# Four attention stages: denominators as a ninth value column, division with queries on partitions, one dense output projection

## What was changed

The values tile becomes 32 columns for each head: 8 values, a ninth column of ones (in c1, of abundances), and 23 zeros. The product of a sequence is now sixteen matmuls of 128 columns, one for each head, in four rounds of four array column groups; a round is issued as soon as its probabilities are there, in slots 4 to 7 for the first sequence and 9 to 12 for the second. ScalarE copies the 128x512 result to SBUF, four transposes bring queries to partitions, VectorE takes the reciprocal of 128x16 denominators and multiplies 128x128, and one more transpose, one copy and one dense matmul give the projection. One PSUM bank ("post") serves these steps in turn; the projection no longer uses the two shared banks.

```diff
-    uses = [("xnT", 0), ("y0", 3), ("q", 0), ("k", 0), ("v", 0)]
+    uses = [("xnT", 0), ("q", 0), ("k", 0), ("v", 0)]
...
-        wo, bo = sb("wo", [128, 4, EMB]), sb("bo", [128, EMB])
+        wo, bo = sb("wo", [128, EMB]), sb("bo", [128, EMB])
...
-        v_raw, v_sb = sb("v_raw", [128, 2, G, EMB]), sb("v", [128, 2, G, EMB])
+        v_raw, v_ext = sb("v_raw", [128, 2, G, EMB]), sb("v_ext", [128, 2, G, HEADS, 32])
...
-        AT = {"pe_y0": 1, "pe_values1": 1, "pe_qk": 3, "pe_v": 5, "pe_values0": 7, "pe_y1": 8,
-              "act_high": 3, "act_recip1": 3, "act_rstd": 6, "act_recip0": 8,
-              "dve_y0": 1, "dve_low": 3, "dve_attend1": 5, "dve_stats": 5, "dve_v": 6, "dve_norm": 7, "dve_y1": 9, "dve_attend0": 9}
+        AT = {"act_high": 3, "act_rstd": 6, "dve_low": 3, "dve_stats": 5, "dve_v": 6, "dve_norm": 7}
         if linear:
-            AT.update({"pe_values1": 2, "act_high": 4, "dve_low": 5})
+            AT.update({"act_high": 4, "dve_low": 5})
+
+        def values_slot(n):
+
+            return n + 4 if n < 4 else n + 5
...
+                pool.memset(v_ext[:], 0.0).then_inc(ones_made, 1)
+                pool.wait_ge(ones_made, 1)
+                pool.memset(v_ext[:, :, :, :, HD:HD + 1], 1.0).then_inc(ones_made, 1)
...
                             a = const["abundance"][:keys, t.ds(G)].unsqueeze(2)
-                            pool.tensor_tensor(v_sb[:keys, r], v_raw[:keys, r], a.broadcast_to([keys, G, EMB]), ALU.mult)
-                            pool.tensor_tensor(den_w[:keys, r], const["ones"][:keys, 0:32].unsqueeze(1).broadcast_to([keys, G, 32]),
-                                               a.broadcast_to([keys, G, 32]), ALU.mult).then_inc(v_ready, 1)
+                            for b in range(G):
+                                a_b = const["abundance"][:keys, t.ds1(G, b)]
+                                pool.tensor_tensor(values_in[:, b], raw_in[:, b], a_b.unsqueeze(2).broadcast_to([keys, HEADS, HD]), ALU.mult)
+                            pool.tensor_copy(v_ext[:keys, r, :, :, HD], a.broadcast_to([keys, G, HEADS])).then_inc(v_ready, 1)
                         else:
-                            pool.tensor_copy(v_sb[:keys, r], v_raw[:keys, r]).then_inc(v_ready, 1)
+                            for b in range(G):
+                                last = pool.tensor_copy(values_in[:, b], raw_in[:, b])
+                            last.then_inc(v_ready, 1)
...
-                def recip_of(s, b):
-
-                    act.wait_ge(values_mm, s.count(8, 4 * b + 4))
-                    need(act, recip_ready, s.count(2, b - 1))
-                    act.activation(logden[:, b, :], den_ps[:], ACT.Ln, bias=const["eps_den" if linear else "zero"][:]).then_inc(logden_ready, 1)
-                    act.wait_ge(logden_ready, s.count(2, b + 1))
-                    need(act, attended_ready, s.count(2, b - 1))
-                    act.activation(recip[:, b, :], logden[:, b, :], ACT.Exp, scale=-1.0).then_inc(recip_ready, 1)
+                def take_out(s, b):
+
+                    act.wait_ge(values_mm, s.count(32, 16 * b + 16))
+                    need(act, out_mm, s.count(2, b - 1))
+                    src, dst = out_ps[:], outT[:, b, :]
+                    if scrambled:
+                        src, dst = src.rearrange("p (g f r) -> p g f r", g=4, f=16), dst.rearrange("p (g r f) -> p g f r", g=4, f=16)
+                    act.activation(dst, src, ACT.Copy).then_inc(outT_ready, 1)
...
+                def normalise_out(s, b):
+                    dve.wait_ge(out_mm, s.count(2, b + 1))
+                    out = post[:].rearrange("p (h c) -> p h c", h=HEADS)
+                    total = out[:, :, HD]
+                    if linear:
+                        dve.tensor_scalar(den[:, b, :], total, const["eps_den"][:], None, ALU.add).then_inc(den_ready, 1)
+                        dve.wait_ge(den_ready, s.count(2, b + 1))
+                        total = den[:, b, :]
+                    dve.reciprocal(recip[:, b, :], total).then_inc(recip_ready, 1)
+                    dve.wait_ge(recip_ready, s.count(2, b + 1))
+                    need(dve, attT_mm, s.count(2, b - 1))
+                    dve.tensor_tensor(attended[:, b, :].rearrange("p (h d) -> p h d", h=HEADS), out[:, :, 0:HD],
+                                      recip[:, b, :].unsqueeze(2).broadcast_to([128, HEADS, HD]), ALU.mult).then_inc(attended_ready, 1)
+
+                def take_attended(s, b):
+                    dve.wait_ge(attT_mm, s.count(2, b + 1))
+                    need(dve, y_mm, s.count(2, b - 1))
+                    dve.tensor_copy(attendedT[:, b, :], post[:, 0:SEQ]).then_inc(attT_ready, 1)
...
-                    dve.tensor_tensor(row_block(s, b), misc[pos[f"y{b}"] % 2][:, 0:EMB], row_block(s, b), ALU.add).then_inc(y_added, 1)
-
-                def attend(s, b):
-                    dve.wait_ge(recip_ready, s.count(2, b + 1))
-                    need(dve, y_mm, s.count(2, b - 1))
-                    def view(tile, order):
-                        return tile.rearrange(f"p (j {order}) -> p j f r", j=4, f=16) if scrambled else tile
-
-
-                    dve.tensor_tensor(view(attended[:, b, :], "r f"), view(out_ps[:], "f r"), view(recip[:, b, :], "f r"), ALU.mult).then_inc(attended_ready, 1)
+                    dve.tensor_tensor(row_block(s, b), post[:, 0:EMB], row_block(s, b), ALU.add).then_inc(y_added, 1)
...
-                        if slot == AT["dve_y0"] and live(D):
+                        if slot == 0 and live(D):
+                            normalise_out(D, 0)
+                        if slot == 1 and live(D):
+                            take_attended(D, 0)
+                        if slot == 3 and live(D):
                             add_y(D, 0)
...
+                        if slot == 5 and live(D):
+                            normalise_out(D, 1)
+                        if slot == 6 and live(D):
+                            take_attended(D, 1)
...
+                        if slot == 8 and live(D):
                             add_y(D, 1)
...
-                def project_out(s, b, t):
-
+                def transpose_out(s, b):
+
+                    pe.wait_ge(outT_ready, s.count(2, b + 1))
+                    need(pe, y_added, s.count(2, b))
+                    for g in range(4):
+                        last = pe.transpose(post[:, g * 128:(g + 1) * 128], outT[:, b, g * SEQ:(g + 1) * SEQ], const["ident"][:])
+                    last.then_inc(out_mm, 1)
+
+                def transpose_attended(s, b):
                     pe.wait_ge(attended_ready, s.count(2, b + 1))
-                    take_bank(f"y{b}", t)
-                    for j in range(4):
-                        last = pe.matmul(misc[pos[f"y{b}"] % 2][:, 0:EMB], attended[:, b, j * SEQ:(j + 1) * SEQ], wo[:, j, :], start=(j == 0), stop=(j == 3))
-                    last.then_inc(y_mm, 1)
+                    pe.transpose(post[:, 0:SEQ], attended[:, b, :], const["ident"][:]).then_inc(attT_mm, 1)
+
+                def project_out(s, b):
+                    pe.wait_ge(attT_ready, s.count(2, b + 1))
+                    pe.matmul(post[:, 0:EMB], attendedT[:, b, :], wo[:], start=True, stop=True).then_inc(y_mm, 1)
...
-                def values(s, b):
-
-                    if b == 0:
+                def values(s, n):
+
+                    b, g = divmod(n, 4)
+                    if n == 0:
                         pe.wait_ge(v_ready, s.count(1, 1))
-
-                    need(pe, attended_ready, s.count(2, b))
-                    need(pe, logden_ready, s.count(2, b))
-                    pe.wait_ge(probs_ready, s.count(8, 4 * b + 4))
-                    for g in range(4):
-                        rows_g = slice(32 * g, 32 * g + 32)
-                        pe.matmul(out_ps[rows_g, :], v_sb[:keys, s.ring, b, rows_g], probs[:keys, 4 * b + g, :], start=True, stop=True, tile_position=(0, 32 * g))
-                    for g in range(4):
-                        rows_g = slice(32 * g, 32 * g + 32)
-                        ones = den_w[:keys, s.ring, b, :] if weighted else const["ones"][:keys, 0:32]
-                        pe.matmul(den_ps[rows_g, :], ones, probs[:keys, 4 * b + g, :], start=True, stop=True, tile_position=(0, 32 * g)).then_inc(values_mm, 1)
+                    if g == 0:
+                        need(pe, outT_ready, s.count(2, b))
+                    pe.wait_ge(probs_ready, s.count(8, n + 1))
+                    for j in range(4):
+                        pe.matmul(out_ps[32 * j:32 * j + 32, g * SEQ:(g + 1) * SEQ], v_ext[:keys, s.ring, b, 4 * g + j, :], probs[:keys, n, j * SEQ:(j + 1) * SEQ],
+                                  start=True, stop=True, tile_position=(0, 32 * j)).then_inc(values_mm, 1)
...
+                        if slot == 9 and live(C):
+                            transpose_out(C, 0)
+                        for n in range(8):
+                            if slot == values_slot(n) and live(C):
```

(93 more changed lines are left out.)

## The computation

```python
# x: 64 sequences of 128 tokens of 128 numbers; ctx: 64 x 120 x 128; 16 heads of 8
x = x + L0_attn(layernorm(x))        # stage a0: linear attention, elu+1 features, causal mask
x = x + L0_xattn(layernorm(x), ctx)  # stage c0: softmax over 120 context tokens
x = x + L0_ffn(layernorm(x))         # stage f0: 16 experts, top 2
x = x + L1_attn(layernorm(x))        # stage a1: softmax, heads by a plain reshape ("scrambled")
x = x + L1_xattn(layernorm(x), ctx)  # stage c1: softmax weighted by each key's abundance
x = x + L1_ffn(layernorm(x))         # stage f1: 8 experts, top 2
# in each attention, for each head h:
#   out[q, h, :] = sum_k p[q, k] v[k, h, :] / sum_k p[q, k]   (a0: + 1e-6 below the line)
#   y = out.reshape(T, 128) @ Wo.T + bo
```

## Baseline

| | |
|---|---|
| device time, median (lowest to highest) of 3 | 3527.8 us (3527.04 to 3528.35) |
| profiled execution: its time, its span | 3526.27 us, 3524.6 us |
| mean granted TensorE clock | 0.92 |
| busy: TensorE / VectorE / ScalarE / GpSimd | 84% / 61% / 53% / 27% |

### Its profile

One profiled execution on the slowest core, in us unless ns is written; L12 is line 12 of the kernel. 1 busy time (PEld: TensorE's weight loads), 2 busy tenths in 40 slices (PEclk: granted clock), 3 DMA queues, 4 the chain that ended last, 5 costly groups with the idle time before them and its releaser, 6 DMA issues. The chain is left out here.

```text
span 3524.6 us, 63975 instructions
## 1 busy us (share of the span) xinstructions
PE 2950.4 (84%) x17280; PEld 1668.6 (47%) x17280; DVE 2158.7 (61%) x5015; ACT 1858.7 (53%) x3702; POOL 962.5 (27%) x1530
## 2 busy tenths in 40 slices
PE   4778868999859999999578878876999959999997
PEld 2444435555412222222144444443555538888886
DVE  4776746666456666666455656554666646666664
ACT  2433426666548888888444545453666643333332
POOL 4333323333210000000265655552344310000000
PEclk9999979999969999999788888887999979999999
DMA  4434333334246556666254454442343420000001
GB/s 92 61 56 60 54 57 84 84 83 86 56 94 120 118 118 118 117 118 126 51 66 61 62 61 61 60 57 60 84 89 86 87 58 1 1 0 0 0 0 49
DMA packets 240144, 237.58 MB, mean 67 GB/s; under 512 B 154189, under 2 KB 208463, under 8 KB 235699
## 3 DMA queue, kind: packets, MB, share of 16 engines
q1 hardware_dynamic: 197555, 170.54, 26.1%
q0 software_dynamic: 42496, 65.92, 10.9%
HBM read 85.43 MB, written 8.39 MB: 27 GB/s over the span
## 5 line engine op out<-in xcount | busy, mean ns | idle before, releaser
L994 ACT ACTIVATE f_act_out<-f_hid 128x512 f32<-128x512 f32 x1024 | 528.8, 611 | 129.9 <-PE f_hid L1172 129.0
L447 ACT ACTIVATE c_probs<-c_bank 120x512 f32<-120x512 f32 x512 | 288.7, 590 | 300.1 <-PE c_bank L757 296.6
L587 DVE TENSOR_REDUCE c_negmax<-c_bank 128x4 f32<-128x480 f32 x512 | 317.8, 649 | 140.8 <-PE c_bank L744 140.6
L1378 ACT ACTIVATE f_silu<-f_bank 128x512 f32<-128x512 f32 x256 | 151.7, 598 | 350.6 <-PE f_bank L1505 350.4
L1048 DVE SCALAR_TENSOR_TENSOR f_prod<-f_exp,f_b,f_spread 128x512 f32<-128x512 f32 x256 | 188.8, 750 | 202.7 <-PE f_exp L1180 187.0
L1180 PE MATMUL f_exp<-f_act_out,f_w 128*32 128x512 f32 x2048 | 292.3, 645 | 1.1 <-ACT f_act_out L994 1.0
L587 DVE TENSOR_REDUCE a_negmax<-a_bank 128x4 f32<-128x512 f32 x256 | 169.8, 684 | 197.5 <-PE a_bank L744 196.3
L1172 PE MATMUL f_hid<-f_h_stack,f_w 50*128 50x512 f32 x1024 | 240.5, 502 | 55.5 <-ACT f_act_out L994 55.1
L757 PE MATMUL a_bank<-stacks_q_blocks,stacks_k_stack 96*128 96x512 f32 (+1 forms) x512 | 244.9, 490 | 41.2 <-DVE a_probs L602 32.5
L744 PE MATMUL c_bank<-stacks_k_blocks,stacks_q_hi 128*128 128x480 f32 x512 | 235.6, 462 | 50.9 <-DMA stacks_k_blocks<-c_k_parts 34.5
L334 POOL DMA_DIRECT2D a_k_placed<-a_k_parts x256 | 186.6, 736 | 267.0 <-DVE a_k_parts L545 267.0
(11 more groups left out here) (220 smaller groups left out, 5851.3 us busy)
## 6 DMA issues: line engine op xcount, KB each, us to landing
f_spread<-f_scratch SPq DMA_DIRECT2D x256, 256.0 KB, 8.3
stacks_k_stack<-c_k_parts POOLq DMA_DIRECT2D x192, 120.0 KB, 3.2
stacks_q_blocks<-a_q_parts SPq DMA_DIRECT2D x512, 32.0 KB
stacks_q_blocks<-c_q_parts SPq DMA_DIRECT2D x512, 32.0 KB
stacks_k_stack<-a_k_parts POOLq DMA_DIRECT2D x96, 128.0 KB, 4.2
f_h_stack<-f_h_parts SPq DMA_DIRECT2D x96, 128.0 KB, 13.8
stacks_q_blocks<-a_q_parts POOLq DMA_DIRECT2D x256, 32.0 KB, 4.5
stacks_q_hi<-c_q_parts SPq DMA_DIRECT2D x64, 128.0 KB
```

The lines of the kernel that those rows point to most:

```text
L447: act.activation(probs[:keys, n, :], scoreT_ps[n % 2][:keys, :], ACT.Exp, scale=scale).then_inc(probs_ready, 1)
L587: dve.tensor_reduce(out=negmax[:, B.ring, :].rearrange("p (j q) -> p j q", j=4)[:, :, g * G + b], in_=score_ps[n % 2][:, 0:4 * keys].rearr ...
L994: act.activation(act_out[:, k % 16, :], hid_ps[:, k % HID_BANKS, :], ACT.Gelu).then_inc(act_ready, 1)
```

## On the chip

Change in run time: +1.4%.

The changed kernel takes 3574.95 us, median of four runs (3572.86 to 3585.19), against 3527.65 us before; the ratio is 1.014, with a 95% interval from 1.012 to 1.0159. It is slower by 1.4%, where 3398 us and a gain were forecast, and the time lies above the forecast range.

A forecast was written before the change was run, and what follows sets the result against it. TensorE was taken to bound c0 and c1, TensorE and VectorE in turn a0, and a step's loop a1. Gains of 40 us in c0 and c1, 45 in a0 and 45 in a1 sum to 130 us: 3398 us, range 3310 to 3490.

The forecast's parts named there:

- Less TensorE work in c0 and c1, 0.8 us a step: In c0 and c1, dropped denominator matmuls and cheaper short value passes save TensorE 0.4 us a sequence, 0.8 us a step.
- After new waits, 0.6 us a step remain: In c0 and c1, new waits cut the 0.8 us saved to 0.6 us a step, 20 us a stage, 40 us for both.
- Spread rounds fill the idle time of a0, 1.4 us a step: In a0, spread rounds fill most of TensorE's 1.55 us and VectorE's 1.48 us idle: 1.4 us a step, 45 us.
- A shorter stretch from scores to query projection in a1, 1.4 us a step: In a1's loop, three rounds, a transpose and a dense matmul replace padded projection and values lump: 1.4 us a step, 45 us.
- The rival named, short passes at 85 ns: Passes with loads cost 85 ns, not 45: c0 and c1 lose 115 us, kernel near 3600 us; chance of slower 0.11.

## Looking back

### Why the prediction was wrong

In what follows a0 and c0 are the self- and cross-attention of the first layer, a1 and c1 those of the second; a step is two sequences, and each stage has 32.

**The main cause.** The change asks ScalarE for one copy of a finished 128x512 block of values in place of ln and exp, and puts that copy where the old ones stood, behind other work of its slot. TensorE's next round of values and its transposes both need it; in c0 and c1 TensorE waits for it twice a step. ScalarE's copy ended 145.5 us of TensorE's idle time in the four attentions; with the copy moved to the front of its slot and nothing else changed, the kernel took 3422.92 us instead of 3574.95, a gain of 2.9% on the kernel before (ratio 0.9715), or 105 of the 130 us forecast, though not where they were forecast: a0 stayed 14 us slower than before. The Trainium skill (TensorE: Matmul & The Clock Gate, the table at its head) says that ScalarE's queue is strictly first in, first out; the trace agrees, the copy runs at 308.17 us only behind the feature map that starts at 307.90, though the last matmuls of its block start at 305.31.

**A second way out, and so a second part of the cause.** The change also spreads the values product into short rounds between other matmuls. With the copy left late and only the four rounds of a sequence issued together, the kernel took 3435.05 us, 2.6% less than before the change. The waits for the copy stayed (91.1 us in c0 and c1, 86.8 in the changed kernel), but the passes cost TensorE 140.4 us there in place of 222.3. So either edit alone removes the loss, and 152 us is what the late copy costs in a kernel with spread rounds; what it costs with the rounds together was not measured, since both edits together were not run.

**Less TensorE work in c0 and c1, 0.8 us a step: about right in the sum, by luck in its terms.** TensorE's busy time fell by 22.3 and 18.6 us over 32 steps, 0.70 and 0.58 us a step. But the values cost 1.74 us a sequence (222.3 us over 128) where 1.45 were estimated, and transposes and dense matmul 1.52 us (86.9, 42.9 and 64.9 us over 128) where 1.35 were. By these groups the change adds nothing and saves nothing: 417.0 us after, 415.8 us before for what they replace (143.2 for the padded projection, 138.1 for values, 134.5 for denominators). Groups of matmuls overlap, so they don't add up to the engine's busy time.

**After new waits, 0.6 us a step remain: this is the step that failed.** The forecast took off 0.2 us a step for new waits. The copy alone ended 86.8 us of idle time over the 64 steps of c0 and c1, 1.36 us a step, and the stages ended 3.8 and 2.4 us slower where 20 us faster were forecast. With the copy moved they took 422.7 and 421.1 us, 55.5 and 45.6 us less than before the change, more than forecast: 38.3 and 33.0 us of it are less busy time of TensorE, the rest less idle time than the kernel before had. The slots of both engines were in the source; following the copy through ScalarE's order, what stands ahead of it and what TensorE does next, was left out.

**Spread rounds fill the idle time of a0, 1.4 us a step: wrong in sign.** a0 went from 459.1 to 497.3 us. The waits that the spread rounds were to fill did go: TensorE's for VectorE's multiply fell from 56.4 to 2.6 us in a0 and a1, its wait for the masked probabilities of a0 from 32.5 to 7.2 us. New ones came in their place, and two costs were not in the sum. One is waits, for ScalarE's copy (1.22 us a step), for VectorE's copy of the transposed result behind the layernorm statistics, and for the single PSUM bank: with all three removed, a0 took 419.7 us. The other is the clock: the granted clock of a0 fell from 0.97 to 0.85, and with useless matmuls filled in ahead of the waits it was 0.99 and a0 took 444.5 us, 52.8 us less. The two overlap: 77.6 us without the waits and 52.8 us with the clock up can't be added. Why the clock fell stays open in part. Idle time alone doesn't order it: a0's TensorE was idle for 104.6 us before (clock 0.97), for 128.8 after (0.85), for 98.7 with the copy moved (0.83), for 74.2 with all three waits removed (0.90), and for 140.3 with the rounds issued together (0.93). Taking out the waits and issuing the rounds together each gave a part of it back. The Trainium skill says (the same page, section "Loop structure matters more than you think") that the loop nest decides whether matmuls run at the full clock. The trace agrees: the same matmuls ran at 0.85 in spread rounds and at 0.93 in rounds issued together.

**A shorter stretch from scores to query projection in a1, 1.4 us a step: 0.6 us of it came, and the rest of the loop took it back.** The forecast rests on one step, with a stretch of 6.25 us behind a wait of 5.01 us for placed keys. Neither stands for the stage: the kernel before waited 84.5 us for these keys in all 32 steps, 2.6 us each, and its stretch was 6.73 us in the mean. After the change it was 6.12 us. But the other part of the loop, from the query projection to the next first scores, which the forecast left as it was, went from 12.88 to 13.57 us; there TensorE waits for ScalarE's copy, 1.17 us in the step whose query projection starts at 2041.21. With the copy moved this part was 12.53 us, and the stage took 649.1 us, 24 us less than before, at a granted clock of 0.74. With the copy late and the four rounds together the stretch was 5.49 us, 1.24 less than before, and the stage took 645.75 us. The clock took a part too: the query projection took about 1.05 us in place of 0.60 in 2 of 31 steps before and in 16 of 31 after, as the granted clock fell from 0.82 to 0.76. What the clock costs in a1 was not measured.

**The rival named, short passes at 85 ns: did not happen.** A pass cost 54 ns of busy time (222.3 us over 4096) where 45 were estimated. The time came out on the side of that rival for another reason. Its own terms, 115 us lost and no gain in a0 and a1, add up to 3643 us and not to the 3600 it names. The chance of 0.11 for a slower kernel was too low for a chain of six handovers between engines priced at 0.2 us a step.

### What to carry to other kernels

When a change turns one product into a chain of small steps over several engines with fixed program order, write for each handover what stands ahead of it on the giving engine and what the taking engine can't start without it; a copy that takes 0.6 us cost 1.36 us a step here, and moving four lines was worth 152 us. Price the work saved and the waits made separately, since TensorE's busy time can fall as forecast while its idle time eats all of it. A change that spreads matmuls into short rounds must be priced with a fallen clock too: a0's fell from 0.97 to 0.85 here. And take a stretch from all steps of a stage and not from one: in a1 before, single steps had 6.25 and 7.70 us.

### What the runs showed of the hardware

- Useless work made a stage faster: 91.0 us of filler matmuls raised the granted clock of a0 from 0.85 to 0.99 and took 52.8 us from it. The three waits a step ahead of which it stood were 0.9 to 1.4 us long.
- One wait less did not raise it: with the 1.22 us wait gone a0 was 24 us faster at a granted clock of 0.83. With all three gone it was 0.90, and with the waits kept and the short rounds issued together 0.93.
- In c0 and c1 the same 32-column passes of 128 moving columns cost 54 ns of busy time each in rounds of eight between other matmuls (222.3 us over 4096), and 34 ns in a row of 32 (140.4 us over 4096).
